# Block scales of two four-bit FFNs: clamping by a second maximum, one factor folded into a product, the scale itself made on GpSimd

## What was changed

In `fp4_round_up`'s place DVE now runs `fp4_peaks` and `fp4_step_up`. The first maximum goes into column 0 of a tile of pairs, whose column 1 holds six times the smallest scale since the stage's start. A second maximum over each pair is the clamped peak. The inverse is that of the peak, and the factor 6 and the factor for ties are a constant of one scalar_tensor_tensor, which replaces the plain product. The scale (peak / 6) is made by POOL ahead of its subtraction, behind a wait for the new semaphores `f4_x_peaked` and `f4_h_peaked`; in `round_last` DVE makes it.

```diff
+class Fp4Peaks(Fp4Scratch):
+    def __init__(self, k, ctx, n):
+        super().__init__(k, ctx, n)
+        self.peak = k.scratch(ctx, "f4_peak", [P, n // F4_BLOCK])
+        self.pairs = k.scratch(ctx, "f4_pairs", [P, n // F4_BLOCK, 2])
...
+def fp4_peaks(nc, f, x, peaked):
+
+    nc.vector.tensor_reduce(f.pairs[:, :, 0], blocked(x), axis=AX.X, op=ALU.max, apply_absolute_value=True)
+    nc.vector.drain()
+    return nc.vector.tensor_reduce(f.peak[:], f.pairs[:], axis=AX.X, op=ALU.max).then_inc(peaked.sem, 1)
+
+
+def fp4_step_up(nc, f, x):
+
+
+    near, step = f.near[:], f.step[:]
+    nc.vector.reciprocal(f.inv[:], f.peak[:])
+    nc.vector.drain()
+    nc.vector.scalar_tensor_tensor(blocked(near), blocked(x), F4_MAX * F4_TIES_DOWN, over(f.inv[:]), op0=ALU.mult,
+                                   op1=ALU.mult)
+    nc.vector.drain()
+
+    nc.vector.tensor_scalar(step, near.bitcast(I32), F4_EXPONENT, None, ALU.bitwise_and)
+    nc.vector.drain()
+    nc.vector.tensor_scalar(step.bitcast(FP32), step.bitcast(FP32), 1.0, F4_ROUND, ALU.max, ALU.mult)
+    nc.vector.drain()
+    return nc.vector.tensor_tensor(near, near, step.bitcast(FP32), ALU.add)
...
-        f_x = [Fp4Scratch(k, ctx, GW) for _ in range(2)]
-        f_h = [Fp4Scratch(k, ctx, W) for _ in range(2)]
+        f_x = [Fp4Peaks(k, ctx, GW) for _ in range(2)]
+        f_h = [Fp4Peaks(k, ctx, W) for _ in range(2)]
...
             def round_hidden(i):
                 f = f_h[i % 2]
 
+                pool.wait_ge(h_peaked.sem, h_peaked.at(i + 1))
+                nc.gpsimd.tensor_scalar(f.scale[:], f.peak[:], 1.0 / F4_MAX, None, ALU.mult)
                 pool.wait_ge(h_up.sem, h_up.at(i + 1))
...
             def round_last(i):
                 f = f_h[i % 2]
+                nc.vector.tensor_scalar(f.scale[:], f.peak[:], 1.0 / F4_MAX, None, ALU.mult)
                 nc.vector.drain()
...
+            for f in f_x + f_h:
+                nc.vector.memset(f.pairs[:, :, 1], F4_MAX * F4_SCALE_MIN)
             n_.moments(dve)
```

More of the change, by code:

```diff
@@ L56 @@
     f4_x_rounded f4_x_t f4_x_copied f4_x_up f4_last f4_products f4_gated f4_h f4_h_up f4_h_rounded f4_h_t f4_h_t_out
-    f4_out f4_added
+    f4_out f4_added f4_x_peaked f4_h_peaked
 """, """
@@ L2567, in fp4_ffn @@
     names = ("f4_x_up", "f4_x_rounded", "f4_x_t", "f4_x_copied", "f4_products", "f4_gated", "f4_h", "f4_h_up",
-             "f4_h_rounded", "f4_last", "f4_h_t", "f4_h_t_out", "f4_out", "f4_added")
-    (x_up, x_rounded, x_t, x_copied, products, gated, hidden, h_up, h_rounded, last_rounded, h_t, h_t_out, out, added) = [
+             "f4_h_rounded", "f4_last", "f4_x_peaked", "f4_h_peaked", "f4_h_t", "f4_h_t_out", "f4_out", "f4_added")
+    (x_up, x_rounded, x_t, x_copied, products, gated, hidden, h_up, h_rounded, last_rounded, x_peaked, h_peaked, h_t, h_t_out, out, added) = [
         k.counter(n) for n in names]
@@ L2592, in round_x @@
                 f = f_x[g % 2]
+                pool.wait_ge(x_peaked.sem, x_peaked.at(g + 1))
+                nc.gpsimd.tensor_scalar(f.scale[:], f.peak[:], 1.0 / F4_MAX, None, ALU.mult)
                 pool.wait_ge(x_up.sem, x_up.at(g + 1))
@@ L2719, in round_x_up @@
                     dve.wait_ge(x_rounded.sem, x_rounded.at(g - 1))
-                fp4_round_up(nc, f_x[g % 2], x_of(g)).then_inc(x_up.sem, 1)
+                fp4_peaks(nc, f_x[g % 2], x_of(g), x_peaked)
+                nc.vector.drain()
+                fp4_step_up(nc, f_x[g % 2], x_of(g)).then_inc(x_up.sem, 1)
             def hide(i):
@@ L2729, in hide @@
                     dve.wait_ge(h_rounded.sem, h_rounded.at(i - 1))
-                fp4_round_up(nc, f_h[i % 2], h[:].rearrange("p s d -> p (s d)")).then_inc(h_up.sem, 1)
+                hidden_of = h[:].rearrange("p s d -> p (s d)")
+                fp4_peaks(nc, f_h[i % 2], hidden_of, h_peaked)
+                nc.vector.drain()
+                fp4_step_up(nc, f_h[i % 2], hidden_of).then_inc(h_up.sem, 1)
             def round_last(i):
                 f = f_h[i % 2]
+                nc.vector.tensor_scalar(f.scale[:], f.peak[:], 1.0 / F4_MAX, None, ALU.mult)
                 nc.vector.drain()
@@ L2771, in fp4_ffn @@
     n_.passed(turn=False, act=NT - ON_DVE, dve=0)
-    for sig in (x_up, x_rounded, x_t, x_copied):
+    for sig in (x_up, x_rounded, x_t, x_copied, x_peaked):
         sig.passed(NG)
@@ L2775, in fp4_ffn @@
     last_rounded.passed(1)
-    for sig in (h_up, h_t, out, added):
+    for sig in (h_up, h_t, out, added, h_peaked):
         sig.passed(NS)
```

## The computation

```python
BLOCK = 16
_GRID = jnp.array([0.0, 0.5, 1.0, 1.5, 2.0, 3.0, 4.0, 6.0], dtype=jnp.float32)
_MID = jnp.array([0.25, 0.75, 1.25, 1.75, 2.5, 3.5, 5.0], dtype=jnp.float32)

def fp4_quant_dequant(x):
    """Blockwise FP4 (E2M1) quantize + dequantize along the last dim."""
    shape = x.shape
    xb = x.reshape(shape[:-1] + (shape[-1] // BLOCK, BLOCK))
    scale = jnp.max(jnp.abs(xb), axis=-1, keepdims=True) / 6.0
    scale = jnp.maximum(scale, jnp.float32(1e-12))
    xn = xb / scale
    idx = jnp.searchsorted(_MID, jnp.abs(xn))
    q = _GRID[idx] * jnp.sign(xn) * scale
    return q.reshape(shape)

def fp4_linear(x, w):
    xq = fp4_quant_dequant(x)
    wq = fp4_quant_dequant(w)
    return jnp.einsum('bsk,nk->bsn', xq, wq)
gate = fp4_linear(x, w_gate)
y = fp4_linear(x, w_up)
h = jax.nn.silu(gate) * y
return fp4_linear(h, w_down)
```

## Baseline

| what | us |
|---|---|
| median of 3 runs | 2201.78 (2200.39 to 2205.2) |
| the profiled execution, by the device | 2200.24 |
| its span in the trace | 2198.4 |
| PE busy | 1845.2 (84%) |
| DVE busy | 1670.5 (76%) |
| ACT busy | 1171.9 (53%) |
| POOL busy | 1066.4 (49%) |

### Its profile

One profiled execution on the slowest core, in us unless ns is written; L12 is line 12 of the kernel. 1 busy time (PEld: TensorE's weight loads), 2 busy tenths in 40 slices (PEclk: granted clock), 3 DMA queues, 4 the chain that ended last, 5 costly groups with the idle time before them and its releaser, 6 DMA issues. The chain is left out here.

```text
span 2198.4 us, 35931 instructions
## 1 busy us (share of the span) xinstructions
PE 1845.2 (84%) x11912; PEld 1450.3 (66%) x11943; DVE 1670.5 (76%) x4281; ACT 1171.9 (53%) x2203; POOL 1066.4 (49%) x922
## 2 busy tenths in 40 slices
PE   4888877968888889978997997996996589999856
PEld 3666664746666667756776885765884467777734
DVE  6989975779998787766777776676777956777787
ACT  3777754337777665534555653334554156666432
POOL 4899861228999656542654763400664321111022
PEclk9999999989999989987997998998998789999977
DMA  4000000000000024405442542002541010000000
GB/s 125 1 1 1 1 4 9 3 1 1 1 1 1 1 76 128 119 13 126 132 118 50 146 128 64 1 0 35 137 126 34 0 50 1 2 1 1 1 1 20
DMA packets 57474, 91.47 MB, mean 42 GB/s; under 512 B 8696, under 2 KB 19768, under 8 KB 57168
## 3 DMA queue, kind: packets, MB, share of 16 engines
q1 hardware_dynamic: 57296, 89.25, 14.7%
HBM read 87.34 MB, written 1.88 MB: 41 GB/s over the span
## 5 line engine op out<-in xcount | busy, mean ns | idle before, releaser
L1047 POOL TENSOR_TENSOR unit_hid_low<-unit_hid,unit_hid_high 128x512 fp32r<-128x512 f32 x272 | 353.1, 1299 | 273.4 <-ACT unit_hid_high L1223 273.2
L806 DVE SCALAR_TENSOR_TENSOR pk_chosen<-bank,pk_least,pk_sums 128x1024 f32<-128x1024 f32 x256 | 325.1, 1272 | 44.9 <-issue 36.0
L670 ACT COPY pk_sums<-bank 128x1024 f32<-128x1024 f32 x256 | 261.0, 1021 | 124.2 <-PE bank L568 123.9
L568 PE MATMUL bank<-pk_pick,pk_sim_both 128*128 128x512 f32 x512 | 191.0, 455 | 105.9 <-DVE pk_chosen L806 105.8
L484 POOL TENSOR_TENSOR pk_chosen<-pk_chosen 128x1024 f32<-128x1024 f32 (+1 forms) x126 | 265.7, 2112 | 13.9 <-DVE pk_chosen L806 13.9
L1104 PE MATMUL bank<-unit_x_high,units_high 128*128 128x512 f32 x544 | 222.5, 409 | 17.1 <-ACT unit_gact L1216 6.7
L1105 PE MATMUL bank<-unit_x_low,units_high 128*128 128x512 f32 x544 | 218.3, 401 | 0.0
L1106 PE MATMUL bank<-unit_x_high,units_low 128*128 128x512 f32 x544 | 217.8, 400 | 0.0
L1223 ACT CAST unit_hid_high<-unit_hid 128x512 fp32r<-128x512 f32 x272 | 166.8, 613 | 60.0 <-DVE unit_hid L1374 31.7
L568 PEld LDWEIGHTS bank<-pk_pick,pk_sim_both 128*128 128x128 f32 x512 | 78.9, 193 | 164.4 <-DVE pk_chosen L806 127.8
L1216 ACT ACTIVATE unit_gact<-bank,units_small 128x512 f32<-128x512 f32 x136 | 93.7, 689 | 104.2 <-PE bank L1106 102.9
(11 more groups left out here) (419 smaller groups left out, 4478.9 us busy)
## 6 DMA issues: line engine op xcount, KB each, us to landing
unit_comb<-comb_dram SPq DMA_DIRECT2D x136, 256.0 KB, 3.3
unit_comb<-comb_dram SPq DMA_DIRECT2D x272, 128.0 KB, 3.1
raw<-in_geglu_units SPq DMA_DIRECT2D x3, 774.0 KB, 6.3
raw<-in_swiglu_units SPq DMA_DIRECT2D x3, 768.0 KB, 9.3
dh_w<-in_de_w SPq DMA_DIRECT2D x1, 1024.0 KB, 6.1
out_x<-x_res SPq DMA_DIRECT2D x1, 1024.0 KB, 5.1
raw<-in_geglu_units SPq DMA_DIRECT2D x1, 967.5 KB, 9.9
raw<-in_swiglu_units SPq DMA_DIRECT2D x1, 960.0 KB, 12.0
```

The lines of the kernel that those rows point to most:

```text
L568: ins = nc.tensor.matmul(sums_ps[:, 2 * b + e, :], both[:, i % 2, h, :], pk.pick[:, e * PK_K // 2:(e + 1) * PK_K // 2, :].rearrange("p i j ...
L670: nc.scalar.copy(sums_sb[:, b, :].rearrange("p (e n) -> p e n", e=2), sums_ps[:, 2 * b:2 * b + 2, :]).then_inc(sums_out.sem, 1)
L806: nc.vector.scalar_tensor_tensor(chosen[:, h, :].rearrange("p (e n) -> p e n", e=2), sums_ps[:, 2 * b:2 * b + 2, :], least2[:, i % 2, h:h ...
L1047: nc.gpsimd.tensor_tensor(hid_low[:, i % HB, :], hid[:, i % HB, :], hid_high[:, i % HB, :].bitcast(FP32), ALU.subtract).then_inc(hidden.se ...
```

## A guess before measuring

Both four-bit FFN stages were taken as bound by VectorE's own chain. Per stage 1.1 + 0.65 (x3) + 0.1 (hide 2) + 4.5 - 0.15 = 6.2, two stages 12.4: 2201.8 - 12.4 = 2189.4 us, range 2184 to 2196.

## Timing with the edit

The kernel now needs 0.68% less time.

| | before | after |
|---|---|---|
| median, us | 2204.59 (2200.39 to 2209.8, 6 runs) | 2188.27 (2185.33 to 2193.13, 6 runs) |
| ratio, 95% interval | | 0.9932 (0.9918 to 0.9946) |
| span of the profiled execution | 2198.4 | 2186.5 |
| first FFN (first operation of VectorE to its first of the next stage) | 91.24 | 83.84 |
| second FFN (first operation of VectorE to its last add) | 87.38 | 79.45 |

The ratio is worth 15.0 us of 2204.6; the two medians differ by 16.3. The two FFNs give 7.40 + 7.93 = 15.3 us, by one profile of each kernel. The two profiled spans differ by only 11.9, because the code ahead of the first FFN, which the change leaves alone, took 3.1 us more in the profiled execution of the changed kernel, and the decay attention 0.34.

The account below looks back on a forecast made before the run.

Parts of the forecast that it names:

- Added: Per quantisation on VectorE: a second maximum of 0.25 (0.22 for x); the scalar_tensor_tensor costs nothing over the plain product.
- What inherits the wait: Steady hide: the product over h loses 0.10 us waiting for GpSimd, L2460 (L2469 after the change) 0.05.
- x1 and x2: Rounding of x1 and x2: gain 0.4 us each, not 1.1, because L2460 waits for GpSimd's L2597.
- Memsets and x0: Stage start: four memsets ahead of the norm lose 0.4 us a stage; rounding of x0 gains 0.2.
- Hide 0 keeps nothing: First hide of a stage: gain 0, since the activation it needs ends late, near 1692.3 instead of 1691.49.
- Hide 1: 1.1: Second hide: 0.6 us in hand from x_rounded(2) being earlier, plus 0.5 from its own small operations.
- Hide 2: Third hide: its add waits for TensorE's project and lower at the low clock; only 0.1 us kept.
- Hides 3 to 7: Late hides: 1.0 us for three, 0.75 for the two with slow TensorE turns, 4.5 a stage.
- rival (a): Product never waits for GpSimd at the shared port, or TensorE stays at the high clock; 2183 us, 12%.
- (b): GpSimd's small scale operation collides each time, L2460 losing 0.3 in 24 quantisations; 6.4 us gained, 2195, 15%.
- (d): GpSimd's 44-element operation takes 1.6 us, not 0.3, holding the port ahead of L2460; slower, 2208 us, 3%.
- (e): No change: gains eaten in all hides because the wait moves on to L2460; 6%.

Follow-up runs that it names:

- Experiment 4: Changed kernel with the scale made by VectorE again, ahead of the inverse, and GpSimd's small operations gone; 2196.88 us once, kernel before 2209.04.
- experiment 1: Kernel before with only the factor for ties moved into the product, L2455 gone; 2200.61 us against 2209.04, ratio 0.996.
- Experiment 3: Changed kernel without the clamp, second maximum, pairs and memsets; 2191.62 us against 2209.04 of the kernel before, ratio 0.9925.
- experiment 5: Changed kernel with GpSimd's small scale operation doubled, the second into a spare tile; 2187.0 us once, kernel before 2204.13.
- Experiments 7: Changed kernel with unread TensorE products, 14 ahead of the first transposes of x and 12 ahead of project(3); 2202.43 us once, kernel before 2204.13.
- 8: Changed kernel with unread TensorE products, 6 from the stage's start and 8 ahead of project(3); 2193.18 us once, kernel before 2203.57.
- 10: Changed kernel with lower(0) before project(3), sixth hide's add before round_last, unread TensorE products, memsets on GpSimd; 2188.12 us, ratio to before 0.9927.
- experiment 9: Changed kernel with the sixth hide's add moved ahead of round_last on VectorE; 2191.97 us once, kernel before 2204.13.
- experiment 2: Changed kernel with the factor taken out of the product as a small VectorE operation of its own; 2197.58 us once, kernel before 2209.04.

## Review

### Why the prediction was right, point by point

The forecast was 2189.4 with 12.4 us gained. Measured were 2188.27 and 15.0 by the ratio. That the two times lie 1.1 us apart is partly luck: the forecast starts from 2201.8, the median of three runs, where six give 2204.59, and it puts the gain 2.6 us too low by the ratio, 3.9 by the medians; the two errors point opposite ways. The mechanism was right but for the first hides, as the steps show:

- **What bounds it.** Right: VectorE's chain, and L2451's excess as waiting for GpSimd. Experiment 4 brings the wait back at 0.81, experiment 1 keeps it at 1.08.
- **Added.** The second maximum was put at 0.25 and 0.22 and took 0.24 and 0.22. The scalar_tensor_tensor was put at nothing over the plain product and costs nothing more. Experiment 3 adds what the sum could not tell: in a late hide the maximum is free.
- **What inherits the wait.** "0.10 us per steady hide" for the product: 0.06. It was to end 4.04 after the end of L2473 and does (2156.82 after 2152.78). "0.05" for L2469: nothing (0.53 in every late hide). GpSimd's small operation was put at 0.3; alone it is 0.32, and its 0.96 in the trace is waiting. Steady hide 0.95 to 1.0: 1.02, period 6.21 for 6.25.
- **x1 and x2.** "Gain 0.4 each": 0.55 (a step of 5.12 became 4.57), with the exchange of holds just as written: L2630 1.52, L2469 1.12. x3: 0.65, measured 0.75 and 0.83.
- **Memsets and x0.** Four memsets show as 0.23 before the norm, not 0.4. They overlap its first operation and cost about 0.1, and x0 ends 0.10 sooner after the stage's start. round_last costs 0.08, not 0.15.
- **Hides 0 and 1.** "Hide 0 keeps nothing" did not hold. It waits for its activation (0.69 and 0.89), but that was put 0.8 later in the first FFN and ends 0.18 later after the stage's start (16.10 for 15.92), and hide 0 itself ends 1.10 and 0.90 earlier. "Hide 1: 1.1", the sum up to there, is 2.13 and 1.91. This is the term that was mis-sized. Of the 0.8 to 1.0 that it is short, 0.6 stands already at the end of x2 (1.2 in hand where the forecast had 0.6). And I moved hide 1's dependence forward by 0.6 at the old speed. Before, project(1) and project(2) of the first FFN took 6.78 us for their 16 matmuls; after, 2.53 and 2.60 at the high clock, so hide 1's wait of 0.9 went altogether.
- **Hide 2.** "I keep 0.1": 0.68 and 0.69. The wait that I feared is that of the add behind hide 2, and it falls into the step of hide 3: in the first FFN it is 1.53, and 0.53 of what had been won is lost there; in the second it is 0.27 and 0.48 is won.
- **Hides 3 to 7.** 4.5: 3.92 and 4.57. "0.75 for the two slow ones" was wrong the other way, since there are no slow turns any more (rival (a)'s half about TensorE's clock). Each of hides 4 to 7 gives 1.02, and in the first FFN one gives 1.39, because VectorE had stood 0.45 us in it before, without a cause that the trace shows ("issue").

Sum per stage 6.2, measured 7.40 and 7.93. The difference of 1.2 and 1.7 is made up so: the sum up to hide 1 is 0.8 to 1.0 of it, hide 2 0.6, x3 and the last rounding 0.2 to 0.3; hide 3's wait takes some of it back. Of rival (a) the port's half fell: the product does wait, as experiment 3 shows. Rivals (b), (d) and (e) fell with the changed kernel's own rows (L2469 0.53 in every late hide) and with experiment 5. Rival (b)'s sum was wrong in any case: 24 times 0.3 and 0.4 for four hides of each stage make 10.4, not 6, and its gain would have been 2.0, its time 2199.8. That TensorE's clock rose because its idle time ahead of project evened out (2.42 and 0.94 us in turn before, 1.60 in each late turn after) is argued from the traces alone, and equal idle times are not enough: in experiment 1 it was 2.36 or 2.37 us ahead of three late turns, and one of the three ran slow (3.75 for 2.60). Experiments 7, 8 and 10 show that its clock depends on what it did just before, in both directions.

### What to carry to other kernels

An operation of 0.2 us that reads 1.1 us is a wait with another engine's name on it. Taking it away is worth the wait only if the next operation of the same kind starts after the other engine is done, so write down when that one will start, as a time after the common anchor, before counting the gain. Where an operation must be added, the place inside such a wait is free (0.24 us for 0 here). An edit at a stage's end can go with a slower start of the next one (experiment 9): measure the stretch behind the edit as well, and over more than one kernel before calling it a cause.

### What the runs showed of the hardware that was not expected

- A small GpSimd operation (44 elements, 0.32 us) that was 0.15 us under way did not delay a two-input product of VectorE (0.89), while GpSimd's 704-element product delayed it until its end, by 0.38 at the most that a late hide showed (1.27 for 0.89) and by 1.12 over x (1.81 for 0.69, experiment 2). Whatever its start inside GpSimd's operation, a product of 704 elements ended 0.74 after GpSimd's operation, and one of 512 ended 0.55 after.
- VectorE's product fits into the 0.14 us between two GpSimd operations: GpSimd's next then takes 0.46 more, and VectorE's next tensor_scalar 0.69 more.
- The time of a stretch that no edit touches (all ahead of the first FFN) lay between 1674.22 and 1684.93 us over these kernels, and in the changed kernel's two profiled executions at 1678.68 and 1678.71. What decides it was not looked into, so totals of two kernels can differ by some us without the edit.
